# A table's scatters moved out of the first stages, into the first projection and a dense net

## The diff under test

The 110 scatters under the first bucket, the second bucket and the first norm are taken out there. 75 scatters are put under the first projection `out0`, and 35 under the dense net `net1` of layer 1, ahead of the 35 of another table that lie there already. The attention keeps 306 of this table and 50 of the other.

```diff
-SRC_AT = (55, 85, 85, 95, 110)
+SRC_AT = (75, 381)
...
-bucket(nc, c, kit, "by_src", ..., by_src, None, deg, side=[(by_src, 0, SRC_AT[0])])
+bucket(nc, c, kit, "by_src", ..., by_src, None, deg)
...
-    bucket(nc, c, kit, "by_dst", ..., by_dst, places,
-           side=[(by_src, SRC_AT[0], SRC_AT[1] - SRC_AT[0])])
+    bucket(nc, c, kit, "by_dst", ..., by_dst, places)
...
-norm_turn(nc, c, "ln0", x, y, yf, table=y_d, side=[(by_src, SRC_AT[2], SRC_AT[4] - SRC_AT[2])])
+norm_turn(nc, c, "ln0", x, y, yf, table=y_d)
...
 turn_project(nc, c, "out0", ...,
-             ... onto=x,
+             ... onto=x, side=[(by_src, 0, SRC_AT[0])],
...
 softmax_sum(nc, c, "att1", ...,
-            [(by_src, SRC_AT[4], C0 - SRC_AT[4]), (by_dst3, 0, DST3_AT[0])])
+            [(by_src, SRC_AT[0], SRC_AT[1] - SRC_AT[0]), (by_dst3, 0, DST3_AT[0])])
...
 network(nc, c, "net1", ...,
-        side=[(by_dst3, DST3_AT[0], DST3_AT[1] - DST3_AT[0])])
+        side=[(by_src, SRC_AT[1], C0 - SRC_AT[1]), (by_dst3, DST3_AT[0], DST3_AT[1] - DST3_AT[0])])
```

More of the change, by code:

```diff
@@ L2934, in model @@
                     (src3_i[:], I["edge3_src"]), (dst3_i[:], I["edge3_dst"]), (as_tiles(x, D), by_tile(I["x"], D))])
-                bucket(nc, c, kit, "by_src", src_i, dst_i, weight, by_src, None, deg, side=[(by_src, 0, SRC_AT[0])])
+                bucket(nc, c, kit, "by_src", src_i, dst_i, weight, by_src, None, deg)
                 with Stage(nc, "dst") as o2:
                     places = Places(o2, C0)
-                    bucket(nc, c, kit, "by_dst", dst_i, src_i, None, by_dst, places,
-                           side=[(by_src, SRC_AT[0], SRC_AT[1] - SRC_AT[0])])
+                    bucket(nc, c, kit, "by_dst", dst_i, src_i, None, by_dst, places)
                     permute(nc, kit, "order", src_i, places, by_dst, ORDER_AT)
@@ L2968, in model @@
                 turn_project(nc, c, "out0", turned(I["L0_gnn_W_neigh"]), D, add_to(x),
-                             before=factors, roots=(inv3, inv2), after=inverted, row=I["L0_gnn_b_self"], onto=x,
+                             before=factors, roots=(inv3, inv2), after=inverted, row=I["L0_gnn_b_self"], onto=x, side=[(by_src, 0, SRC_AT[0])],
                              make=lambda V, t, buf: V.tensor_scalar(buf[:], acc[:, t * (D + 1):t * (D + 1) + D], inv[:, t:t + 1],
@@ L3021, in model @@
                     network(nc, c, "net1", af, 1, 512, ACT.Gelu, I["L1_gnn_ffn_w1"], I["L1_gnn_ffn_b1"], I["L1_gnn_ffn_w2"],
-                            I["L1_gnn_ffn_b2"], c["ones"], y, side=[(by_dst3, DST3_AT[0], DST3_AT[1] - DST3_AT[0])])
+                            I["L1_gnn_ffn_b2"], c["ones"], y, side=[(by_src, SRC_AT[1], C0 - SRC_AT[1]), (by_dst3, DST3_AT[0], DST3_AT[1] - DST3_AT[0])])
                 gamma_norm(nc, c, "ln1b", y, I["L1_gnn_ln2_g"], I["L1_gnn_ln2_b"], x,
```

## What the kernel has to compute

```python
# layer 0: mean over the neighbours
neigh_sum = jax.ops.segment_sum(feat[src], dst, num_segments=3125)
deg = jax.ops.segment_sum(jnp.ones(...), dst, num_segments=3125)
h = (feat @ W_self.T + b_self) + (neigh_sum / jnp.maximum(deg, 1.0)[:, None]) @ W_neigh.T
...
# layer 1: attention over the same edges, then a dense net
out = jax.nn.gelu(out @ ffn_w1 + ffn_b1, approximate=False) @ ffn_w2 + ffn_b2
...
# layer 2: weighted sum over the edges by SOURCE
deg = jax.ops.segment_sum(ew_sl, row_sl, num_segments=N)
msgs = xw[col_sl] * norm[:, None]
h7 = jax.ops.segment_sum(msgs, row_sl, num_segments=N) + b
```

## The kernel as it stood

| | |
|---|---|
| time, median of 3 runs | 7130.37 us (7130.19 to 7131.95) |
| the profiled execution's own time | 7131.22 us |
| its span in the profile | 7129.4 us |
| PE (TensorE matmul) busy | 4887.0 us, 69% |
| DVE (VectorE) busy | 4048.9 us, 57% |
| POOL (GpSimd) busy | 3666.8 us, 51% |
| ACT (ScalarE) busy | 1357.5 us, 19% |
| scatters of this table on POOL, 416 | 427.7 us busy, 1028 ns each |

### One profiled run, no edit

The page is one execution under the profiler, slowest core; times in us unless marked ns, Lnnn a source line. Parts: engine busy times, 40 slices in busy tenths (PEclk is TensorE's granted clock), DMA queues, the critical chain, the costliest instruction groups (busy, mean ns, idle before and its releaser), DMA issues. The chain is left out here.

```text
span 7129.4 us, 103812 instructions
## 1 busy us (share of the span) xinstructions
PE 4887.0 (69%) x24002; PEld 3751.7 (53%) x24003; DVE 4048.9 (57%) x13015; ACT 1357.5 (19%) x4594; POOL 3666.8 (51%) x4192
## 2 busy tenths in 40 slices
PE   5757886967888798749975554754444444668865
PEld 3116775636666677548863433643333333448854
DVE  7866664058999899750125553254444443666532
ACT  0000002133333222222220003220010002331111
POOL 3657773026666577501136776527757771770023
PEclk6876776989999899969987777865555555765587
DMA  0003333336666544115543331012221111110045
GB/s 29 2 19 105 104 105 74 105 101 200 210 211 212 140 128 128 47 35 192 194 147 102 104 105 28 15 36 52 53 41 28 26 26 24 8 8 0 0 153 170
DMA packets 333064, 617.83 MB, mean 87 GB/s; under 512 B 98778, under 2 KB 217499, under 8 KB 322672
## 3 DMA queue, kind: packets, MB, share of 16 engines
q0 software_dynamic: 154032, 314.79, 17.8%
q1 hardware_dynamic: 178620, 301.32, 12.9%
q10 hardware_dynamic: 260, 0.02, 0.0%
HBM read 506.86 MB, written 109.00 MB: 86 GB/s over the span
## 5 line engine op out<-in xcount | busy, mean ns | idle before, releaser
L752 PE MATMUL sum_ps<-sum_rows,sum_oh 128*125 128x256 f32 x1760 | 719.8, 540 | 372.9 <-DMA sum_rows<-z,sum_idx_s 247.3
L752 PEld LDWEIGHTS sum_ps<-sum_rows,sum_oh 128*125 128x125 f32 x1760 | 402.5, 258 | 483.3 <-issue 311.9
L247 POOL DMA_INDIRECT sorted_by_src<-graph_by_src_records,graph_by_src_row x416 | 427.7, 1028 | 296.7 <-issue 125.2
L1210 DVE TENSOR_REDUCE scores_top<-scores_ps 125x8 f32<-125x1024 f32 x440 | 534.6, 1217 | 45.8 <-PE scores_ps L1284 20.9
L616 POOL DMA_INDIRECT sum3a_rows<-z,sum3a_idx_s x440 | 417.1, 948 | 263.4 <-issue 133.2
L1098 POOL DMA_INDIRECT scores_rows<-kv,scores_idx_s x440 | 419.5, 953 | 255.7 <-issue 193.9
L616 POOL DMA_INDIRECT sum3b_rows<-z2t,sum3b_idx_s x440 | 416.1, 946 | 191.0 <-issue 126.5
L616 POOL DMA_INDIRECT sum_rows<-z,sum_idx_s x440 | 417.5, 949 | 157.0 <-issue 127.3
L616 POOL DMA_INDIRECT sum_rows<-y,sum_idx_s x440 | 417.0, 948 | 145.3 <-issue 118.8
L1280 PE MATMUL scores_ps<-scores_far,scores_away 128*125 128x512 bf16 x880 | 349.0, 397 | 144.0 <-DVE scores_top L1210 142.3
L752 PE MATMUL sum3b_ps<-sum3b_rows,sum3b_oh 128*125 128x64 f32 x880 | 211.7, 421 | 330.6 <-DMA sum3b_rows<-z2t,sum3b_idx_s 303.8
(11 more groups left out here) (650 smaller groups left out, 11919.1 us busy)
## 6 DMA issues: line engine op xcount, KB each, us to landing
net1r_w<-in_L_ffn_W SPq DMA_DIRECT2D x64, 1024.0 KB
v_sorted<-scores_rows SPq DMA_DIRECT2D x110, 512.0 KB, 4.8
att_rows<-v_sorted SPq DMA_DIRECT2D x110, 512.0 KB
net_w<-in_L_ffn_W SPq DMA_DIRECT2D x60, 512.0 KB
net_w<-in_L_ffn_w SPq DMA_DIRECT2D x16, 1024.0 KB
out<-net1r_y SPq DMA_DIRECT2D x32, 256.0 KB
out<-net_y SPq DMA_DIRECT2D x28, 256.0 KB
sum_rows<-y,sum_idx_s POOLq DMA_INDIRECT x440, 2.8
```

The lines of the kernel that those rows point to most:

```text
L247: pool.indirect_dma_start(table.sorted_d, bass.IndirectOffsetOnAxis(ap=table.row[:, n:n + 1], axis=0), table.records[:, n * FIELDS:(n + 1) ...
L752: ins = nc.tensor.matmul(ps[st.slot % 2][:, u * 256:u * 256 + width], oh[st.slot][:, u * 128:u * 128 + P], rows[st.slot][:, u * width:(u + ...
L1210: V.tensor_reduce(top[st.slot % 2][:, u * heads:(u + 1) * heads], ps[u % 2][:].rearrange("p (h e) -> p h e", e=EC), AX.X, ALU.max).then_in ...
```

## Expected

No single engine was taken as the bound: each stage ends at a barrier, set by its slowest queue. 7130.4 + 56 (projection) + 1 (dense net) - 8 (relief) = 7179 us, 8 times in 10 between 7168 and 7189.

## On the chip

The kernel now needs 0.87% more time.

The changed kernel takes 7191.42 us (median of 4 runs, 7187.61 to 7194.48) against 7130.28 us (4 runs, 7128.71 to 7131.95): ratio 1.0087, 95% interval 1.0072 to 1.0102, or 61 us more. The forecast was 7179 us with a range of 7168 to 7189 us: the right direction, 12 us short, and the time lies 2.4 us above the range.

A forecast was written before the change was run, and what follows sets the result against it.

The forecast's parts named there:

- The path: First projection: 75 scatters issue only after GpSimd's additions, taking 94.5 us, and every queue waits at the barrier; +56 us.
- some 2 us for the last to land and be seen and about 1 for the barrier: End of the first projection: after scatters end at about 1229, the next stage starts near 1232 instead of 1176.
- the projection's term: First projection: 75 scatters behind GpSimd's additions delay the next stage's start by +56 us.
- it just fits: 0 to +2 us: Dense net: 35 more scatters, 44 us, and one more landing wait bring GpSimd to about 3077 or 3078; VectorE ended 3079.05.
- The estimate of the last landing: Dense net: one more wait for landings, with 35 more scatters, brings GpSimd to about 3077 or 3078 us.
- The relief: -8 us: Early stages: first norm at most a microsecond or two, degree one-hots 5 us, second bucket perhaps 1 or 2; together -8.
- The 5 us forecast for the first bucket: Under the degree: VectorE's one-hots take 156 ns against 170 ns beside scatters; 14 ns on some 380 is 5 us.
- The scatters of the first norm set no end: First norm: GpSimd already idled 11.61 us before its next gather, so removing 25 scatters gives at most a microsecond or two.

## Afterwards

### Why the forecast had the direction and not the size

**Main cause.** The kernel became 61 us slower because 75 scatters (indirect DMAs) stand behind 25 additions in GpSimd's queue of the first projection, and the stage cannot end before they are issued, landed and drained. Before, that stage was done by 1174.5 us, 1.3 us before the next one started at 1175.80 us; after, the next one starts at 1232.97 us. With the 75 alone moved there, the kernel took 7196.72 against 7135.22 us, +61.5, and the stage 120.56 instead of 58.95 us. With 50 there the stage took 87.43 us, with 25 there 59.32.

**The path was right.** It was said that the scatters can be issued only after the additions, at 1.26 us each, and that every queue waits for them at the barrier. The trace after has them from 1129.93 to 1224.50 us, 94.57 us for 75.

**The step that failed: "some 2 us for the last to land and be seen and about 1 for the barrier".** It took 8.47 us: 1.41 until the last had landed, 6.18 for GpSimd's drain at the end of its program, and 0.88 for the barrier. The drain takes 0.082 us for each scatter that the stage issued: 2.10 us for 25, 4.14 for 50, 6.18 for 75. The prediction put the projection's term at +56 us; it measured +61.8. No run took the drain away, but the next stage's first work follows its end by 0.88 us. The trace of the kernel before could have shown it. The head of layer 2 is the same function with 80 scatters behind the same additions. These are its last scatter and VectorE's next work in the kernel before (timeline):

```profile
4449.79 0.95 POOL L247 DMA_INDIRECT sorted_by_dst<-model_by_dst_records,model_by_dst_row  x1 [0.31 <-issue]
...
4459.72 6.66 DVE L2814 TENSOR_REDUCE route_tot<-l_yf 128x2 f32<-128x6250 f32 x1 [64.86 <-PEq L61]
```

8.98 us from the end of the last scatter to the next stage, and VectorE idle for 64.86 us before it: the measured price of ending a stage on GpSimd's scatters, and a stage that already ended on them.

**The dense net: "it just fits: 0 to +2 us".** This was the forecast for 35 more scatters under the dense net of layer 1, and +1 us stood for it in the sum. The stage took 4.7 us more in the changed kernel and 4.9 with the 35 moved there alone. The estimate of the last landing was right. The drain of 35 + 35 scatters, 5.77 us, was missing: before, 2.91 us of drain lay hidden under other work.

**The relief: -8 us.** This was the forecast of what the early stages give back when 110 scatters leave them. It was some 4.7 us by the projection's additions, both in the changed kernel (4.66) and with the 110 scatters sent nowhere at all (4.67). The 5 us forecast for the first bucket, where VectorE builds one-hots for the degree, were 2.86: the one-hots beside no scatter take 67.92/416 = 163 ns, not the 156 ns read from 32 of them in a window of 5 us behind the scatters. Such a window also counts the pieces that its two ends cut: one of the kernel after, 174.3 to 179.3 us, again has 32 in 5.00 us, where the whole loop gives 163 ns each. The rest of the 4.7 us is tied to no stage: with 35 scatters left under the first bucket and none under the second bucket and the norm, the additions began only 0.95 us earlier. The scatters of the first norm set no end, as was said: before, GpSimd was done there at 539.96 us and the stage's last queue at 541.91.

The misses all lie on one side: 5.8 us in the projection, about 4 in the dense net, 3 in the relief; together 13 us, against 12.4 us by which the time was missed. With traces that shift by 1 to 2 us, that they agree so closely is in part luck.

### What to carry to other kernels

Work put under a stage is free only up to that stage's slack on its own queue, counted from where the queue is free (here from the last addition): the first projection hides 25 scatters, and each one from the 50th to the 75th cost 1.33 us. An estimate from this: 61.8/1.33 = 46 of the 75 were exposed, so some 28 would have fitted. Measure the price of ending a stage on a queue where the trace has such a stage already, from the last busy row to the first row of the next stage, instead of adding up a landing and a barrier. Where a window gives the rate of undisturbed work, take the rate over the longest stretch there is, and not over a few microseconds.

### What was not expected of the hardware

In the stages that wait for their scatters to land, GpSimd's drain at the end of its program costs 0.082 to 0.085 us for each scatter that it has issued there, from 20 (1.69 us) to 91 (7.49 us) of them, whether the wait for the last landing was 1.4 or 5.2 us. It does not go on growing: 146 took 8.05 us, and the attention's 356 between 8.06 and 9.12. Nor does it hold for every indirect DMA: behind the 440 gathers of the attention's scores, in the kernel before, the drain took 2.33 us, 23.9 us after the last gather. Whether the time in between or the kind of the DMA makes that difference is open. The drain stands in no busy time of the page, and shows there only as idle time of the other engines ended by the barrier's line. What the drain does inside was not tried.
